# Second attention: part of the rounding moved from GpSimd to VectorE

**Trace summary.** The page is one execution under the profiler, slowest core; times in us unless marked ns, Lnnn a source line. Parts: engine busy times, 40 slices in busy tenths (PEclk is TensorE's granted clock), DMA queues, the critical chain, the costliest instruction groups (busy, mean ns, idle before and its releaser), DMA issues. The chain is left out here.

```text
span 1878.5 us, 26198 instructions
## 1 busy us (share of the span) xinstructions
PE 1615.0 (86%) x9011; PEld 912.6 (49%) x9011; DVE 1110.0 (59%) x2176; ACT 846.7 (45%) x1521; POOL 345.4 (18%) x374
## 2 busy tenths in 40 slices
PE   5899999999999998588999458888888888699993
PEld 1555555555555554475555224444343443547772
DVE  4564645455464544544777858888888888231112
ACT  1433443434343434440444328868778787212210
POOL 0000000000000000000000016656556566020013
PEclk9899999999999999799999759989899999789997
DMA  9100000000000000500110069989899899688974
GB/s 298 41 1 20 0 20 0 20 0 20 0 20 4 16 5 0 218 1 23 34 34 26 1 229 173 162 144 160 144 162 151 147 164 151 152 275 288 337 246 131
DMA packets 350957, 188.74 MB, mean 100 GB/s; under 512 B 306242, under 2 KB 312302, under 8 KB 350862
## 3 DMA queue, kind: packets, MB, share of 16 engines
q1 hardware_dynamic: 346574, 173.60, 39.7%
q0 software_dynamic: 4288, 13.90, 2.1%
HBM read 90.86 MB, written 21.23 MB: 60 GB/s over the span
## 5 line engine op out<-in xcount | busy, mean ns | idle before, releaser
L1140 PE MATMUL d_pS<-K3T,d_Q3T 96*128 96x512 bf16 (+1 forms) x1152 | 320.7, 390 | 73.1 <-DVE d_mx L1334 54.2
L1283 ACT ACTIVATE d_E<-d_pS,d_nm,d_qstep 128x1024 int16<-128x1024 f32 (+1 forms) x288 | 331.4, 1151 | 97.7 <-PE d_pS L1140 84.2
L1334 DVE TENSOR_REDUCE d_mx<-d_pS 128x1 f32<-128x1024 f32 (+1 forms) x300 | 340.5, 1155 | 36.9 <-PE d_pS L1140 30.6
L1246 POOL CAST d_I<-d_E 128x1024 bf16<-128x1024 int16 (+1 forms) x300 | 297.1, 999 | 220.1 <-ACT d_E L1283 173.8
L1140 PEld LDWEIGHTS d_pS<-K3T,d_Q3T 96*128 96x128 bf16 x1152 | 85.2, 100 | 233.6 <-DVE d_mx L1334 141.7
L351 ACT ACTIVATE a_P<-a_pS,a_nm,a_qscale 100x461 f32<-100x461 f32 x128 | 94.2, 736 | 229.4 <-DVE a_nm L458 229.3
L831 POOL MEMSET identb<- 128x128 bf16 x1 | 0.2, 204 | 855.9 <-POOLq L546 855.9
L456 DVE TENSOR_REDUCE a_mx<-a_pS 100x1 f32<-100x461 f32 x128 | 81.2, 634 | 102.8 <-PE a_pS L255 99.4
L223 PE MATMUL a_pR<-a_wq,a_xnT 128*100 128x512 f32 x256 | 121.4, 619 | 6.7 <-DVE a_qr L409 5.9
L254 PE MATMUL a_pS<-a_kT,a_qT 128*100 128x461 f32 x256 | 120.7, 553 | 4.6 <-ACT a_kT L347 2.6
L283 PE MATMUL a_pY<-a_wo,a_aT 128*100 128x512 f32 x256 | 115.8, 595 | 5.3 <-DVE a_aT L477 5.3
(11 more groups left out here) (298 smaller groups left out, 2441.3 us busy)
## 6 DMA issues: line engine op xcount, KB each, us to landing
e_w<-in_w SPq DMA_DIRECT2D x28, 704.0 KB, 7.3
e_w<-in_w SPq DMA_DIRECT2D x28, 512.0 KB, 8.4
xslot<-d_zero SPq DMA_DIRECT2D x28, 256.0 KB, 7.9
e_got<-xslot SPq DMA_DIRECT2D x28, 256.0 KB, 4.7
yslot<-e_y POOLq DMA_DIRECT2D x28, 256.0 KB, 6.9
a_kr<-in_ctxT SPq DMA_DIRECT2D x8, 722.0 KB, 4.0
scratch<-in_ctxF SPq DMA_DIRECT2D x11, 512.0 KB, 3.8
e_w<-in_w SPq DMA_DIRECT2D x28, 192.0 KB, 9.6
```

The lines of the kernel that those rows point to most:

```text
L1140: mm = nc.tensor.matmul(out[:, a:a + n], Q3T[:, i, :], K3T[:, i, key + a:key + a + n], start=True, stop=True)
L1246: nc.gpsimd.tensor_copy(I[:, u % 2, key:key + keys], E[:, u % 2, key:key + keys]).then_inc(rounded, 1)
L1283: nc.scalar.activation(E[:, u % 2, key:key + keys], pE[s][:, 0:keys], ACT.Exp, bias=nm[:, u % 2:u % 2 + 1], scale=qpack[:, i:i + 1] if pac ...
L1334: nc.vector.tensor_reduce(mx[:, first + s:first + s + 1], pM[s][:, 0:PIECE[s][1]], AX, ALU.max)\
```

**Timings so far.**

- median of 3 runs: 1875.52 us (1875.43 to 1878.38)
- profiled execution: 1880.28 us, its span 1878.5 us
- busy over the span: TensorE 86%, VectorE 59%, ScalarE 45%, GpSimd 18%
- 1300 to 1400 us, in the second attention: TensorE 85.23, VectorE 88.37, ScalarE 77.39, GpSimd 60.17 us busy; DMA 93%

**Task.**

```python
q = _fq_sym(q, axis=-1)          # rounded to -127..127, one step per row
k = _fq_sym(k, axis=-1)
v = _fq_sym(v, axis=2)
attn = jnp.einsum('bhqd,bhkd->bhqk', q, k)
attn = jax.nn.softmax(attn.astype(jnp.float32), axis=-1)
attn = _fq_unsigned(attn, axis=-1)   # round(x / (max / 255)) * (max / 255)
out = jnp.einsum('bhqk,bhkd->bhqd', attn, v)
```

**Modification.** VectorE copies the first piece of unit u from E to I, between the second and the third maximum of unit u + 1; GpSimd copies the second and third piece. One semaphore that counted all roundings becomes two, one for each engine. The wait for the transposes of unit u - 2, which must have read I before it is overwritten, stands now before the first copy of each of the two engines. SyncE and ScalarE wait for the semaphore of the engine that does the piece.

```diff
@@ semaphores
-        nm_ready, pad_ready, rounded = sem("nm_ready"), sem("pad_s"), sem("rounded")
+        nm_ready, pad_ready = sem("nm_ready"), sem("pad_s")
+        dve_rounded, pool_rounded = sem("dve_rounded"), sem("pool_rounded")
@@ sync
-                sp.wait_ge(rounded, PARTS * u + 2)
+                sp.wait_ge(dve_rounded, u + 1)
+                sp.wait_ge(pool_rounded, 2 * u + 1)
                 sp.dma_start_transpose(IT[:, b, 0:CUT, :], I[:, u % 2, 0:128 * CUT]).then_inc(it_in[b], 16)
-                sp.wait_ge(rounded, PARTS * u + 3)
+                sp.wait_ge(pool_rounded, 2 * u + 2)
                 sp.dma_start_transpose(IT[:, b, CUT:NK, :], I[:, u % 2, 128 * CUT:128 * NK]).then_inc(it_in[b], 16)
@@ gpsimd
-                for s in range(PARTS):
+                for s in range(1, PARTS):
                     key, keys = PIECE[s]
-                    if s == 0 and u >= 2:
+                    if s == 1 and u >= 2:
                         pool.wait_ge(it_in[(u - 2) % NIT], 32 * ((u - 2) // NIT + 1))
                     pool.wait_ge(e_done[s], u + 1)
-                    nc.gpsimd.tensor_copy(I[:, u % 2, key:key + keys], E[:, u % 2, key:key + keys]).then_inc(rounded, 1)
+                    nc.gpsimd.tensor_copy(I[:, u % 2, key:key + keys], E[:, u % 2, key:key + keys]).then_inc(pool_rounded, 1)
@@ scalar, exps
-                if u >= 2:
-                    act.wait_ge(rounded, PARTS * (u - 2) + s + 1)
+                if u >= 2 and s == 0:
+                    act.wait_ge(dve_rounded, u - 1)
+                elif u >= 2:
+                    act.wait_ge(pool_rounded, 2 * (u - 2) + s)
@@ vector
+            def rounds(u):
+
+                if u >= 2:
+                    dve.wait_ge(it_in[(u - 2) % NIT], 32 * ((u - 2) // NIT + 1))
+                dve.wait_ge(e_done[0], u + 1)
+                nc.vector.tensor_copy(I[:, u % 2, 0:PIECE[0][1]], E[:, u % 2, 0:PIECE[0][1]]).then_inc(dve_rounded, 1)
...
                 if u + 1 < NU:
                     maximum(u + 1, 1)
+                if u < NU:
+                    rounds(u)
                 if i == 0 and not packed:
                     normalise(t + 1)
```

**Estimate beforehand.** VectorE was taken to set the pace of the second attention: 0.6 us a unit, less about 0.15 us of present waiting, 100 times 0.45 us, 45 us, less some 4 us for ScalarE: about 1917 us, range 1890 to 1952.

**Outcome.** The kernel now needs 0.90% more time.

The kernel after takes 1892.94 us (median of 4, 1889.03 to 1898.74) against 1875.97 us before: a ratio of 1.0090, 95% interval [1.0062, 1.0119]. That is 17 us slower; the prediction had forecast 41 us slower. The profiled execution took 1898.74 us, the slowest of the four; its span is 1896.9 us.

What follows compares the result with a forecast made beforehand.

Steps and rivals of the forecast that it cites:

- VectorE bounds this stretch, so an added cast makes the kernel slower: In the second attention VectorE sets the pace, GpSimd is idle; the moved cast was forecast to slow the kernel, chance 0.86.
- The cast takes 0.4 us, and another 0.2 us for issue and because two maxima no longer run back to back: Between VectorE's second and third maximum: cast 0.4 us, issue about 0.1, parted maxima 0.1, so 0.6 us a unit.
- 0.15 us a unit vanish in waits for TensorE: Before VectorE's maxima: about 0.15 us a unit of the added time should vanish in the present wait for TensorE.
- VectorE meets the wait for the transposes: Risk of worse: VectorE, in order, meets the wait for transposes two units back, which held GpSimd 24 times for 38.1 us.
- The two engines' casts may hinder each other: Risk of worse, given no size: the casts of VectorE and GpSimd hinder each other.

**Why the direction was right and the size wrong.**

**The main cause.** VectorE sets the pace of the second attention, and it works in order. The change cost it two things there, of about the same size: the length of the cast and the wait for the DMA transposes of two units back, which must have read the buffer before it is overwritten. With a third buffer for the rounded integers, so that this wait is gone, the slowdown fell from 0.90% to 0.32%, about 11 us of 17; the same third buffer in the kernel before brought no gain (ratio 1.0016, interval 0.9993 to 1.0040), so this is a cost of the change. With the cast cut to 2 of 1024 elements the slowdown fell from 0.90% to 0.47% (8 us), and with the third buffer already there from 0.32% to -0.29% (11 us). So of the 17 us, by the ratios, 11 us go to the wait and 11 to the length, and 5 us come back in all that is left, mainly GpSimd's lighter load. That this adds up proves nothing, as the last term is what the first two leave over. Each of these differences is uncertain by 4 to 7 us.

The wait is one and the same in both kernels; only the engine in whose stream it stands differs. At the turn from one tile to the next, in the kernel before (VectorE, GpSimd):

```profile
1346.12 2.16 DVE L1334 TENSOR_REDUCE d_mx<-d_pS 128x1 f32<-128x1024 f32 x2 [0.22 <-PE d_pS L1140]
...
1348.23 1.04 POOL L1246 CAST d_I<-d_E 128x1024 bf16<-128x1024 int16 x1 [2.17 <-DMA d_IT<-d_I]
1348.37 0.16 DVE L1341 TENSOR_REDUCE d_top<-d_mx 128x1 f32<-128x3 f32 x1
```

and in the kernel after (VectorE, GpSimd, TensorE):

```profile
1350.85 0.43 DVE L1346 CAST d_I<-d_E 128x1024 bf16<-128x1024 int16 x1 [1.60 <-DMA d_IT<-d_I]
1350.88 2.13 POOL L1248 CAST d_I<-d_E 128x1024 bf16<-128x1024 int16 x2 [3.20 <-DMA d_IT<-d_I]
...
1351.19 1.03 DVE L1338 TENSOR_REDUCE d_mx<-d_pS 128x1 f32<-128x840 f32 x1
...
1352.28 0.60 PE L1142 MATMUL d_pS<-K3T,d_Q3T 96*128 96x512 bf16 x2 [1.44 <-DVE d_mx L1338]
```

Before, GpSimd stands still for 2.17 us while VectorE goes through its second and third maximum. After, VectorE stands still for 1.60 us with the third maximum behind the cast, and TensorE waits 1.44 us for that maximum.

**The same with TensorE's clock held equal.** Of the kernel before 62 executions are on record with their mean granted clock. They lie near a straight line: 1878.9 us at 0.940, and 10 us more for each 0.01 less of clock, with a spread of 1.6 us around it. Against this line the kernel after, at 0.935, lies 10 us above; the rest of its 17 us goes with the lower clock. With the third buffer it lies 3 us above, with the cast of 2 elements 2 us above, with both 6 us below, with the first piece not rounded at all 6 us below, and with GpSimd casting that piece as well, into a spare buffer, 17 us above. So at equal clock the wait costs 7 to 9 us, the length 7 to 9 us, and GpSimd's lighter load gives back 6 to 7 us. This compares executions and is no experiment: what lowered the clock is open, and with seven more matmuls in TensorE's pause the clock was higher (0.940) and the time the same, 14 us above the line.

**The prediction, step by step.**

- *VectorE bounds this stretch, so an added cast makes the kernel slower*: right. Without any rounding of the first piece the time was that of the kernel before (ratio 1.0001), and a second cast of the same piece added 23 us by the ratios (29 by the medians, 19 at equal clock).
- *The cast takes 0.4 us, and another 0.2 us for issue and because two maxima no longer run back to back*: the cast was 0.42 us, but the 0.2 us did not show. In a plain unit the next maximum started 0.33 us after the cast, before the cast had ended; over the stretch the cast held 35.3 us instead of the 60 forecast. The maxima together cost the same as before (342.9 against 343.5 us, start to start). This is the term that failed: mis-sized by 25 us, where the forecast was too high by 24 (41 against 17 us). That the two agree so well is luck in part: the sum also left out the next cost and the last return of this list, which nearly cancel.
- *0.15 us a unit vanish in waits for TensorE*: about right, 12.7 us over 100 units in the profile, of which 6.9 us stood unmarked between the bias step and the next maximum.
- *VectorE meets the wait for the transposes*: named as a risk, but with no term in the sum. The marked waits are only 6.7 us (with those for the exponentials), yet taking the transposes' wait away gave 11 us by the ratios and 7 us at equal clock. In that profile VectorE's marked waits for TensorE were shorter as well, 16.3 us instead of 21.6.
- *The two engines' casts may hinder each other*: they did, but seldom. Five of VectorE's 100 casts began while a GpSimd cast ran, and took 0.52 us instead of 0.42. What the sum missed is the other side: GpSimd's casts had held up VectorE's small operations all along, 1.06 us instead of 0.17 us for 16 elements; with a third fewer of them VectorE won back 9.2 us in the profile. By the ratios it is not sure how much of it reaches the end: the 2-element cast with three buffers was 0.29% faster than the kernel before (5 us), while leaving the rounding out with two buffers was not (ratio 1.0001). At equal clock both are 6 us faster.

**What to carry to other kernels.**

When work moves to another engine, its waits move with it: list what the instruction must wait for, and ask what stands behind it in the new engine's order. A wait that cost nothing in a slack engine (38.1 us of GpSimd's time before the change) was worth 7 to 11 us in the engine that sets the pace, and one more buffer removed it. Price an added operation by the distance between two starts rather than by its duration (0.33 us against 0.42 here), and look for operations that take far longer beside another engine's work than alone before calling that engine's work free.

**What was not expected of the hardware.**

A VectorE operation on 16 elements lasted until GpSimd's cast had ended, without any marked wait: 1056 ns as the median of seven, 175 ns with GpSimd lighter loaded. Not every operation is held: in the kernel before, the reciprocal on 16 elements at 1325.84 us took 254 ns while a GpSimd cast ran (1325.75 to 1326.79 us), no longer than without one.

In the stretches below TensorE's granted clock fell behind a pause in which TensorE waited for VectorE. Windows around the steps of q in the kernel before (stretch; busy us and counts of TensorE, its weight loads, VectorE, ScalarE, GpSimd; granted clock; DMA share; GB/s):

```profile
1402.00:1409.00 7.00, 3.34 (x34) 1.41 (x33) 6.40 (x10) 2.77 (x7) 2.97 (x3) 0.93 1.02 151
1409.00:1414.00 5.00, 3.75 (x34) 1.65 (x33) 4.49 (x7) 3.72 (x6) 2.60 (x3) 0.76 0.50 93
1414.00:1419.00 5.00, 4.22 (x45) 1.98 (x43) 4.50 (x7) 4.16 (x6) 2.67 (x3) 1.00 0.68 127
```

and in the kernel after:

```profile
1406.00:1413.00 7.00, 4.51 (x40) 1.81 (x39) 6.14 (x16) 4.53 (x8) 2.47 (x4) 0.94 0.98 135
1413.00:1418.00 5.00, 4.62 (x38) 2.17 (x36) 4.92 (x6) 2.75 (x5) 1.47 (x2) 0.50 0.74 138
1418.00:1423.00 5.00, 4.94 (x39) 2.32 (x37) 2.86 (x6) 3.39 (x6) 1.23 (x2) 0.56 0.77 143
```

Behind TensorE's pause (3.66 us before, 2.08 us after, waiting for the second maximum) the clock fell to the lower of its two levels, 1.2 GHz, in both; the shorter pause was followed by the longer stretch at half clock, about 10 us against 3.4 (10 us in four of the six tiles of the kernel after), and VectorE's busy time there fell to 2.86 of 5 us. Between executions of one and the same kernel the time went with the mean granted clock: the kernel before took 1872.65 us at 0.945 and 1890.17 us at 0.927. Seven more matmuls in the pause only moved the fall, by 4 to 10 us. What sets the length of the stretch at half clock was not settled.
